# An attention and mixture-of-experts layer: router scores by tanh, one product for the group mask, normalised rows on VectorE

## The chip, the cores and the metric

The kernel runs on one core of a Trainium2 chip. The metric is the device time of one execution in microseconds (us). The engines of the core run their own instruction streams and meet at semaphores: TensorE (PE, with PEld for its weight loads), VectorE (DVE), ScalarE (ACT), GpSimd (POOL), and SyncE (SP), whose queue issues every DMA here.

## The reference, cut to what matters

The input `x` is 16 sequences of 256 tokens with 128 features, 4,096 tokens in all. The layer is an attention block and a block of 64 experts, each behind a normalisation that is modulated per sequence:

```python
h = layernorm(x) * (1 + ca) + sa
x = x + ga * attention(h, Wk, Wq, Wv)          # causal, softmax over 256
h = layernorm(x) * (1 + cb) + sb
x = x + gb * moe(h)

# in moe, per token:
scores = sigmoid(h @ gate_w.T) + gate_bias      # 64 experts in 8 groups of 8
group_scores = scores.reshape(T, 8, 8).max(-1)
group_mask = 4 best groups, repeated over their experts
topk_w, topk_i = top_k(scores * mask, 6)
comb[topk_i] = topk_w / (topk_w.sum() + 1e-8)
routed = sum over experts of comb * down(silu(gate(h)) * up(h))
shared = the same with two shared experts and weight 1
```

`layernorm(x)` is `(x - mean) / sqrt(var + 1e-5)`.

## The kernel before, in words

Tokens are worked in eight chunks of 512 (`CT`), each four tiles of 128 tokens (`TPC`) and two sequences (`BPC`). The kernel has a first part, a software pipeline over the chunks that ends with the expert weights of every token (`comb`), and a second part that runs the shared experts and then passes over pairs of experts, eight chunks to a pass. The change touches the first part alone.

The first part is a loop of `NC_ + 3` iterations on DVE (line 1049) with matching loops on PE (line 795), ACT (line 607) and POOL (line 441). Each engine's order is written out by hand. In iteration i DVE works on four chunks at once: `a = i+1` (first normalisation), `b = i-1` (softmax maxima, residual, second normalisation), `r = i-3` (routing steps 0 to 5) and `d = i-4` (routing steps 6 to 11). A full iteration, with all four, occurs for i = 4, 5 and 6.

- The first normalisation of chunk a: DVE takes statistics (L883, L889), adds eps (L895); POOL raises to the power -0.5 (`rstd`, L405); DVE makes `shift = -mean*rstd` (L900); ACT makes the rows `xn = rstd*x + shift`, four instructions of 128 columns (L501); PE transposes them (L664), ACT modulates them into `hT` (L492). The second normalisation of chunk b is the same, into `h2T`.
- The attention of chunk b: PE scores (L695 to L699), DVE maxima (L908) for its two sequences, ACT exponentials (L528), PE transposes (L706), ACT copies (L537), PE products (L718 to L721), DVE residual into `x_all` (L921).
- The router of chunk r: PE logits (L735), ACT `exp(-logit)` (L549), then on DVE step 0 adds 1 (L937), step 1 takes the reciprocal (L939), step 2 adds the bias (L943), step 3 takes the group maxima (L945), steps 4 and 5 mark the four best groups (L949, L952), step 6 multiplies scores and mask, one instruction for each of four tiles (L956), steps 7 and 8 find the six best and strike them (L963, L966), steps 9 to 11 sum and invert. Each step waits for `route_step` of the step before, so the order interleaves them with other work.
- POOL in iteration i: `rstd` for chunk i+1; `combine` (L434, L437) of chunk i-4, two products that end in `comb`; `rstd` for the second normalisation of chunk i-1; `wv_g` (L421); then `split_rows` of chunk i-2, a rounded copy (L410) and a difference (L412) of `h2T`.

After the loop DVE finishes the routing of chunk 7 (line 1108 on), while PE begins the shared experts. PE's shared pass takes the transposed `comb` of chunk 6 before its second chunk (L744) and so waits there for DVE's routing of chunk 6 and POOL's `combine`. SP's DMA issues are not touched.

Of the kernel before, what the change touches and what calls it, by code (L numbers as in the profile page):

```python
# [30 lines left out]
ALU = mybir.AluOpType  # L31
# [3 lines left out]
P = 128  # L35
# [8 lines left out]
NSH = 2  # L44
ROUTE_STEPS = 11
LIST = E + 2
# [15 lines left out]
def build(nc, x, cT, wmod, wqT, wkT, wv, gate_wT, gate_bias, w_gu, w_down, ga_dram, comb_dram, out):  # L62
    with ExitStack() as ctx:
# [26 lines left out]
        gate_sb = sb("gate_sb", [P, E])  # L90
        bias_sb = sb("bias_sb", [P, E])
        modT = sb("modT", [P, NMOD, BATCH])
        ga_row = sb("ga_row", [BATCH, D])
# [14 lines left out]
        rsum = sb("rsum", [P, TPC])  # L108
        shift = [sb(f"shift{n}", [P, TPC]) for n in (1, 2)]
        wv_g = [sb(f"wv_g{n}", [P, BPC, D]) for n in range(2)]  # L110
# [8 lines left out]
        grp_top = sb("grp_top", [P, TPC, 8])  # L119
        grp_rest = sb("grp_rest", [P, TPC, GROUPS + 8 - TOPG])  # L120
        masked = sb("masked", [P, TPC, E + 8 - TOPK])
        top = sb("top", [P, TPC, 8])
# [50 lines left out]
        rsum_done = sem("rsum_done")  # L173
        route_step = sem("route_step")
        up_copied = sem("up_copied")
        x_in = [sem(f"x_in{c}") for c in range(NC_)]
# [10 lines left out]
        rstd_done = [sem(f"rstd{n}_done") for n in (1, 2)]  # L187
        shift_done = [sem(f"shift{n}_done") for n in (1, 2)]
        xn_done = [sem(f"xn{n}_done") for n in (1, 2)]
# [14 lines left out]
        logit_mm = sem("logit_mm")  # L204
        logit_exp = sem("logit_exp")
        picked = sem("picked")
# [280 lines left out]
        def _(act_e):  # L487
# [57 lines left out]

            def router_exp(c):
                act_e.wait_ge(logit_mm, c + 1)
                wait(act_e, picked, c - 1)
                nc.scalar.activation(score[c % 2][:].rearrange("p t e -> p (t e)"), logit_ps[:, 0:TPC * E], ACT.Exp,  # L549
                                     scale=-1.0).then_inc(logit_exp, 1)  # L550

# [50 lines left out]
            nc.scalar.activation(silu_c[:], cT_sb[:], ACT.Exp, scale=-1.0).then_inc(expc_done, 1)  # L602
            normalised(0, 0)
# [44 lines left out]
        def _(pe):  # L648
# [81 lines left out]
            def router(c):  # L730

                pe.wait_ge(h2T_done, c + 1)
                wait(pe, logit_exp, c)
# [128 lines left out]
        def _(dve):  # L862
# [65 lines left out]
            def route(c, step):  # L928


                if step == 0:
                    dve.wait_ge(logit_exp, c + 1)
                else:
                    dve.wait_ge(route_step, ROUTE_STEPS * c + step)
                sc = score[c % 2][:]
                if step == 0:
                    ins = v.tensor_scalar(sc, sc, 1.0, None, ALU.add)  # L937
                elif step == 1:
                    ins = v.reciprocal(sc, sc)  # L939
                elif step == 2:  # L940
                    if c == 0:
                        dve.wait_ge(weights_in, 16 * 3)
                    ins = v.tensor_tensor(sc, sc, bias_sb[:].unsqueeze(1).broadcast_to([P, TPC, E]), ALU.add)  # L943
                elif step == 3:
                    ins = v.tensor_reduce(grp[:, :, 0:GROUPS], sc.rearrange("p t (g e) -> p t g e", g=GROUPS),  # L945
                                          AX_X, ALU.max)
                elif step == 4:
                    for t in range(TPC):
                        ins = v.max(grp_top[:, t, :], grp[:, t, :])  # L949
                elif step == 5:  # L950
                    for t in range(TPC):
                        ins = v.match_replace(grp_rest[:, t, :], grp_top[:, t, :], grp[:, t, :], 2 * BIG)  # L952
                elif step == 6:
                    wait(dve, comb_done, c)
                    for t in range(TPC):
                        ins = v.scalar_tensor_tensor(  # L956
                            out=masked[:, t, 0:E].rearrange("p (g e) -> p g e", g=GROUPS),
                            in0=grp_rest[:, t, 0:GROUPS].unsqueeze(2).broadcast_to([P, GROUPS, GE]), scalar=2 * BIG,
                            in1=sc[:, t, :].rearrange("p (g e) -> p g e", g=GROUPS),
                            op0=ALU.is_equal, op1=ALU.mult)  # L960
                elif step == 7:
                    for t in range(TPC):
                        ins = v.max(top[:, t, :], masked[:, t, :])  # L963
                elif step == 8:
                    for t in range(TPC):
                        ins = v.match_replace(rest[:, t, :], top[:, t, :], masked[:, t, :], 0.0)  # L966
                elif step == 9:
                    ins = v.tensor_reduce(wsum[:], top[:, :, 8 - TOPK:], AX_X, ALU.add)
                elif step == 10:
                    ins = v.tensor_scalar(wsum[:], wsum[:], 1e-8, None, ALU.add)  # L970
# [12 lines left out]
            variance_eps(0, 0)  # L983
            shifts(0, 0)
            dve.wait_ge(mod_mm, 2)
# [63 lines left out]
            for i in range(NC_ + 3):  # L1049
# [6 lines left out]
                if has_d:  # L1056
                    route(d, 6)
                if has_b:
                    maxima(b, 1)
                if has_d:  # L1060
                    route(d, 7)
                if has_a:
                    sum_stats(0, a)
                if has_d:
                    route(d, 8)
                if has_a:
                    mean_variance(0, a)
                if has_d:
                    route(d, 9)
                if has_a:  # L1070
                    variance_eps(0, a)
                if has_d:
                    route(d, 10)
                if has_b:
                    sum_inverses(b)
                if has_d:
                    route(d, 11)
                if i == 1:
# [6 lines left out]
                if has_a:  # L1085
                    shifts(0, a)
                if has_r:
# [12 lines left out]
                if has_r:  # L1100
                    route(r, 4)
                    route(r, 5)
                if has_b:
                    shifts(1, b)

# [4 lines left out]
            v.tensor_reduce(act_any[:, 0:1], comb_sum[:, 0:c], AX_X, ALU.max).then_inc(act_any_done, 1)  # L1110
            route(c, 6)
            dve.wait_ge(act_any_done, 1)
            v.tensor_scalar(act[:, 0:1], act_any[:, 0:1], 0.0, None, ALU.is_gt).then_inc(act_done, 1)
            route(c, 7)
# [3 lines left out]
            v.tensor_scalar(onehot[:], place_no[0:E, :], pos[:, 0:1], act[:, 0:1], ALU.is_equal,  # L1118
                            ALU.mult).then_inc(onehot_done, 1)
            route(c, 8)  # L1120
            route(c, 9)
            route(c, 10)
            route(c, 11)

# [91 lines left out]
```

## Time and profile before

| | before |
|---|---|
| median of 3 runs | 387.91 us (387.84 to 390.01) |
| span of the profiled execution | 381.4 us |
| median less that span | 6.5 us |
| PE busy | 334.8 us (88%) |
| DVE busy | 327.3 us (86%) |
| ACT busy | 228.5 us (60%) |
| POOL busy | 220.0 us (58%) |
| mean granted TensorE clock | 0.970 |

The span runs from the first to the last instruction of the profiled execution. That execution's own time is not listed by itself; what lies around its span is taken as the 6.5 us of the third row. The first part of the kernel is roughly the first 130 us of the span; PE's shared and expert work fills the rest almost without a gap. Where the text speaks of a pitch it means the time from the start of one instruction to the start of the next on the same engine: on DVE a record ends some 0.08 us after the next one has started.

### The profile page before, as it was taken

How to read it: one execution, taken by the hardware profiler on the slowest of the kernel's cores; microseconds unless marked ns; L12 is line 12 of the kernel's file. 1: busy time of each engine (PE TensorE's matmuls, PEld its weight loads, DVE VectorE, ACT ScalarE, POOL GpSimd, SP SyncE). 2: the span in 40 equal slices, each digit the busy share in tenths (PEclk: the TensorE clock that was granted, in tenths of full speed). 3: DMA queues.
4: the chain of work that ended last, by engine and by line, in shares of the span. 5: the costliest groups of instructions: out<-in, count | busy, mean ns of one | idle time of the engine just before them, and what ended most of it. 6: DMA issues, size and time to landing. Idle time of an engine off the chain costs nothing.

```text
span 381.4 us, 6261 instructions
## 1 busy us (share of the span) xinstructions
PE 334.8 (88%) x1598; PEld 256.6 (67%) x1598; DVE 327.3 (86%) x878; ACT 228.5 (60%) x484; POOL 220.0 (58%) x218
## 2 busy tenths in 40 slices
PE   3886887857856699999999999999999999999993
PEld 3565666745645465777777777777777777777661
DVE  2466799999989948999999999999999999999664
ACT  3367886866565376656566565656656565665461
POOL 3112445253525456867686776858687786868450
PEclk9999999998986899999999999999999999999998
DMA  6710000000001037929293855839385673938024
GB/s 167 210 49 0 1 3 14 2 15 15 14 2 27 15 91 167 217 46 214 40 216 83 172 129 112 183 69 215 85 172 118 123 168 72 217 74 170 0 83 137
DMA packets 24453, 37.24 MB, mean 98 GB/s; under 512 B 9952, under 2 KB 20336, under 8 KB 20976
## 3 DMA queue, kind: packets, MB, share of 16 engines
q1 hardware_dynamic: 24432, 37.00, 43.4%
q8 instruction: 8, 0.13, 0.2%
q14 instruction: 13, 0.11, 0.1%
HBM read 33.82 MB, written 3.17 MB: 97 GB/s over the span
## 4 chain that ended last, share of the span: by engine, by line
POOL 38%; issue 24%; DVE 17%; PE 8%; ACT 4%; SPq 3%; DMA 3%; POOLq 1%; DVEq 0%; ACTq 0%
POOL weighted L463 27%; POOL rstd L405 3%; DVE score L939 3%; POOL wd_lo L473 2%; POOL gu_lo L471 2%; DVE hidden L1022 2%; DVE masked L956 2%; ACT hid_hi L579 2%; DVE x_all L921 2%; PE bank L777 2%; DVE stats L883 2%; SPq L284 2%; POOL gu_lo L469 1%; DMA ga_all<-ga_dram 1%; DVE neg_max L908 1%
## 5 line engine op out<-in xcount | busy, mean ns | idle before, releaser
L463 POOL TENSOR_TENSOR weighted<-silu,comb_b 128x512 f32<-128x512 f32 x104 | 135.1, 1300 | 58.7 <-ACT silu L564 58.6
L757 PE MATMUL bank<-h_hi,gu_lo 128*128 128x512 f32 x224 | 94.6, 422 | 0.3 <-issue 0.3
L564 ACT ACTIVATE silu<-bank 128x512 f32<-128x512 f32 x112 | 67.0, 598 | 46.4 <-PE bank L759 46.1
L1027 DVE TENSOR_TENSOR hid_lo<-hidden,hid_hi 128x512 fp32r<-128x512 f32 x98 | 81.3, 830 | 11.0 <-ACT hid_hi L579 3.1
L758 PE MATMUL bank<-h_lo,gu_hi 128*128 128x512 f32 x224 | 88.7, 396 | 0.0
L579 ACT CAST hid_hi<-hidden 128x512 fp32r<-128x512 f32 x98 | 61.0, 622 | 46.2 <-DVE hidden L1022 45.8
L759 PE MATMUL bank<-h_hi,gu_hi 128*128 128x512 f32 x224 | 88.5, 395 | 0.0
L1022 DVE TENSOR_TENSOR hidden<-bank,weighted 128x512 f32<-128x512 f32 x104 | 70.7, 679 | 6.7 <-POOL weighted L463 6.5
L1034 DVE TENSOR_TENSOR acc<-bank,acc 128x512 f32<-128x512 f32 x106 | 71.6, 676 | 0.1
L757 PEld LDWEIGHTS bank<-h_hi,gu_lo 128*128 128x128 f32 x224 | 42.6, 190 | 25.3 <-DVE hidden L1022 13.4
L405 POOL TENSOR_TENSOR rstd<-var_eps,half_neg 128x4 f32<-128x4 f32 x16 | 16.1, 1008 | 58.9 <-DVE var_eps L895 58.8
L759 PEld LDWEIGHTS bank<-h_hi,gu_hi 128*128 128x128 f32 x224 | 42.5, 190 | 10.0
L758 PEld LDWEIGHTS bank<-h_lo,gu_hi 128*128 128x128 f32 x224 | 42.8, 191 | 6.4 <-issue 1.2
L771 PE MATMUL bank<-hid_lo,wd_hi 128*128 128x512 f32 x98 | 38.9, 397 | 0.6 <-DVE hid_lo L1027 0.6
L768 PE MATMUL bank<-hid_hi,wd_lo 128*128 128x512 f32 x98 | 38.7, 395 | 0.0
L769 PE MATMUL bank<-hid_hi,wd_hi 128*128 128x512 f32 x98 | 38.6, 394 | 0.0
L501 ACT ACTIVATE xn<-x_all,shift,rstd 128x128 f32<-128x128 f32 x64 | 26.5, 498 | 5.6 <-DVE shift L900 5.6
L771 PEld LDWEIGHTS bank<-hid_lo,wd_hi 128*128 128x128 f32 x98 | 18.4, 188 | 5.3 <-DVE hid_lo L1027 1.0
L768 PEld LDWEIGHTS bank<-hid_hi,wd_lo 128*128 128x128 f32 x98 | 18.4, 188 | 4.3 <-issue 0.3
L769 PEld LDWEIGHTS bank<-hid_hi,wd_hi 128*128 128x128 f32 x98 | 18.4, 188 | 4.0
L528 ACT ACTIVATE probs<-bank,neg_max 128x128 f32<-128x128 f32 (+1 forms) x32 | 13.1, 419 | 10.5 <-DVE neg_max L908 10.5
L664 PE MATMUL bank<-ident,xn 128*128 128x128 f32 x64 | 11.2, 304 | 8.7 <-ACT xn L501 8.7
(163 smaller groups left out, 499.2 us busy)
## 6 DMA issues: line engine op xcount, KB each, us to landing
comb_b<-comb_dram SPq DMA_DIRECT2D x52, 512.0 KB, 6.8
x_all<-x SPq DMA_DIRECT2D x8, 256.0 KB, 5.6
out<-y SPq DMA_DIRECT2D x8, 256.0 KB, 2.3
gu_raw<-w_gu SPq DMA_DIRECT2D x28, 64.0 KB, 3.9
ga_all<-ga_dram SPq DMA_DIRECT2D x1, 1024.0 KB, 4.8
comb_dram<-combT SPq DMA_DIRECT2D x8, 128.0 KB, 2.3
wd_raw<-w_down SPq DMA_DIRECT2D x26, 32.0 KB, 3.1
wmod_sb<-wmod SPq DMA_DIRECT2D x1, 384.0 KB, 4.3
```

The costliest lines, as they stand in the source:

```text
L463: nc.gpsimd.tensor_tensor(weighted[c % 2][:], silu[c % 2][:], comb_b[u][:, chunk_cols(c)], ALU.mult).then_inc(weighted_done, 1)
L564: nc.scalar.activation(silu[c % 2][:], gate_ps[c % 2][:], ACT.Silu).then_inc(silu_done, 1)
L579: nc.scalar.copy(hid_hi[c % 2][:], hidden[c % 2][:]).then_inc(high_done, 1)
L757: nc.tensor.matmul(dst[:], gu_lo[u][:, half, :], hi, start=True, stop=False)
L758: nc.tensor.matmul(dst[:], gu_hi[u][:, half, :], lo, start=False, stop=False)
L759: nc.tensor.matmul(dst[:], gu_hi[u][:, half, :], hi, start=False, stop=True).then_inc(done, 1)
L768: nc.tensor.matmul(dst[:], wd_lo[u][:], hi[:], start=True, stop=False)
L769: nc.tensor.matmul(dst[:], wd_hi[u][:], hi[:], start=False, stop=False)
L771: nc.tensor.matmul(dst[:], wd_hi[u][:], lo[:], start=False, stop=True).then_inc(down_mm, 1)
L1022: v.tensor_tensor(hidden[c % 2][:], up_ps[c % 2][:], weighted[c % 2][:], ALU.mult).then_inc(hidden_done, 1)
L1027: v.tensor_tensor(hid_lo[c % 2][:], hidden[c % 2][:], hid_hi[c % 2][:], ALU.subtract).then_inc(low_done, 1)
L1034: v.tensor_tensor(a, out_ps[c % 2][:], a, ALU.add).then_inc(acc_done, 1)
```

## The change

The router takes `tanh(logit/2)` in place of `exp(-logit)`; with `sigmoid(x) = 0.5*tanh(x/2) + 0.5` the score becomes one DVE instruction with a second operand `bias_half = gate_bias + 0.5`, made once. Routing has eleven numbered steps (0 to 10) in place of twelve, and is interleaved anew. The group mask becomes a compare on 32 values for each partition and one product over 256. The rows of both normalisations are made by DVE as `(x - mean)*rstd`, four instructions of 128 columns at the places where `shift` was computed; `shift` and ACT's rows are gone.

```diff
-ROUTE_STEPS = 11
+ROUTE_STEPS = 10
...
-            def normalised(k, c):
-                act_e.wait_ge(shift_done[k], c + 1)
-                wait(act_e, xnT_done[k], c)
-                for t in range(TPC):
-                    ins = nc.scalar.activation(xn[k][:, t, :], x_all[:, TPC * c + t, :], ACT.Identity,
-                                               bias=shift[k][:, t:t + 1], scale=rstd[k][:, t:t + 1])
-                ins.then_inc(xn_done[k], 1)
...
-                nc.scalar.activation(score..., logit_ps[:, 0:TPC * E], ACT.Exp, scale=-1.0).then_inc(logit_exp, 1)
+                nc.scalar.activation(score..., logit_ps[:, 0:TPC * E], ACT.Tanh, scale=0.5).then_inc(logit_tanh, 1)
...
                 if i >= 2:
-                    normalised(1, i - 2)
+                    expert_rows(i - 2)
                 if i >= 2:
-                    expert_rows(i - 2)
-                if i + 1 < NC_:
-                    normalised(0, i + 1)
-                if i >= 2:
-                    router_exp(i - 2)
+                    router_tanh(i - 2)
...
             def variance_eps(k, c):
                 dve.wait_ge(mean_done[k], c + 1)
-                wait(dve, xn_done[k], c)
...
-            def shifts(k, c):
+            def normalised_rows(k, c):
                 dve.wait_ge(rstd_done[k], c + 1)
-                v.scalar_tensor_tensor(out=shift[k][:], in0=mv[k][:, :, 0], scalar=-1.0, in1=rstd[k][:],
-                                       op0=ALU.mult, op1=ALU.mult).then_inc(shift_done[k], 1)
+                wait(dve, xnT_done[k], c)
+                for t in range(TPC):
+                    ins = v.tensor_scalar(xn[k][:, t, :], x_all[:, TPC * c + t, :], mv[k][:, t, 0:1],
+                                          rstd[k][:, t:t + 1], ALU.subtract, ALU.mult)
+                ins.then_inc(xn_done[k], 1)
...
                 if step == 0:
-                    ins = v.tensor_scalar(sc, sc, 1.0, None, ALU.add)
+                    ins = v.scalar_tensor_tensor(out=sc, in0=sc, scalar=0.5,
+                                                 in1=bias_half[:].unsqueeze(1).broadcast_to([P, TPC, E]),
+                                                 op0=ALU.mult, op1=ALU.add)
-                elif step == 1: ins = v.reciprocal(sc, sc)
-                elif step == 2: ins = v.tensor_tensor(sc, sc, bias_sb..., ALU.add)
+                elif step == 1: group maxima (was 3)
+                elif step == 2: max (was 4)
+                elif step == 3: match_replace (was 5)
+                elif step == 4:
+                    ins = v.tensor_scalar(grp_in[:], grp_rest[:, :, 0:GROUPS], 2 * BIG, None, ALU.is_equal)
+                elif step == 5:
+                    wait(dve, comb_done, c)
+                    ins = v.tensor_tensor(masked..., sc..., grp_in[:].unsqueeze(3).broadcast_to(...), ALU.mult)
-                elif step == 6: for t in range(TPC): scalar_tensor_tensor(masked[t], grp_rest[t], 2*BIG, sc[t], is_equal, mult)
+                steps 6 to 10: what 7 to 11 were
```

The new order of DVE's loop:

```diff
   maxima(b, 0)
-  route(d, 6)
+  route(d, 5)
   maxima(b, 1)
-  route(d, 7); sum_stats(0, a); route(d, 8); mean_variance(0, a); route(d, 9); variance_eps(0, a)
-  route(d, 10); sum_inverses(b); route(d, 11)
+  route(d, 6); sum_stats(0, a); route(d, 7); mean_variance(0, a); route(d, 8); variance_eps(0, a)
+  route(d, 9); sum_inverses(b); route(d, 10)
+  at i == 0: bias_half = bias_sb + 0.5
   route(r, 0)
-  shifts(0, a)
+  normalised_rows(0, a)
   route(r, 1); residual(b); route(r, 2); sum_stats(1, b); route(r, 3); mean_variance(1, b); variance_eps(1, b)
-  route(r, 4); route(r, 5); shifts(1, b)
+  route(r, 4); normalised_rows(1, b)
```

Behind the loop the same steps follow with their new numbers, and the old step 8 (now 7) of chunk 7 stays behind the one-hot of the expert list.

## Rows read from the trace of the kernel before

**Rows 1.** Busy time by engine in one stretch: us, busy us (count), clock, DMA.
```profile
71.00:84.00 13.00, 9.02 (x68) 7.67 (x68) 12.23 (x64) 9.34 (x27) 5.51 (x7) 1.00 0.06 13
```
**Rows 2.** Timeline of DVE, one full iteration: start, us, operation [idle before <-releaser].
```profile
69.44 0.17 DVE L895 TENSOR_SCALAR var_eps<-mean_var 128x4 f32<-128x4 f32 x1
...
69.81 0.26 DVE L937 TENSOR_SCALAR score<-score 128x256 f32<-128x256 f32 x1
70.73 0.68 DVE L900 SCALAR_TENSOR_TENSOR shift<-mean_var,rstd 128x4 f32<-128x4 f32 x1 [0.66 <-POOL rstd L405]
71.33 1.74 DVE L939 RECIPROCAL score<-score 128x256 f32<-128x256 f32 x1
72.99 1.02 DVE L921 SCALAR_TENSOR_TENSOR x_all<-bank,rsum,x_all 128x128 f32<-128x128 f32 x4
73.94 0.41 DVE L943 TENSOR_TENSOR score<-score,bias_sb 128x256 f32<-128x256 f32 x1
...
75.05 0.40 DVE L945 TENSOR_REDUCE grp<-score 128x32 f32<-128x256 f32 x1
...
75.77 0.17 DVE L895 TENSOR_SCALAR var_eps<-mean_var 128x4 f32<-128x4 f32 x1
75.85 0.38 DVE L949 MAX8 grp_top<-grp 128x8 f32<-128x12 f32 x4
...
77.06 0.68 DVE L900 SCALAR_TENSOR_TENSOR shift<-mean_var,rstd 128x4 f32<-128x4 f32 x1
77.66 0.61 DVE L908 TENSOR_REDUCE neg_max<-bank 128x1 f32<-128x128 f32 x2
78.19 1.69 DVE L956 SCALAR_TENSOR_TENSOR masked<-grp_rest,score 128x64 f32<-128x64 f32 x4
...
80.34 0.60 DVE L963 MAX8 top<-masked 128x8 f32<-128x66 f32 x4
...
82.81 0.17 DVE L895 TENSOR_SCALAR var_eps<-mean_var 128x4 f32<-128x4 f32 x1
```
**Rows 3.** Timeline of POOL in the same iteration.
```profile
70.66 0.73 POOL L434 TENSOR_TENSOR comb<-masked,rest 128x256 f32<-128x256 f32 x1
71.47 0.61 POOL L437 TENSOR_TENSOR comb<-comb,wsum 128x256 f32<-128x256 f32 x1
...
76.99 0.72 POOL L421 TENSOR_TENSOR wv_g<-wv_sb,ga_all 128x256 f32<-128x256 f32 x1
77.66 0.61 POOL L410 CAST h_hi<-h2T 128x512 fp32r<-128x512 f32 x1
78.35 1.31 POOL L412 TENSOR_TENSOR h_lo<-h2T,h_hi 128x512 fp32r<-128x512 f32 x1
```
**Rows 4.** Line 956, window 78 to 80.2: min/median/max ns, first and last start.
```profile
L956 DVE SCALAR_TENSOR_TENSOR masked<-grp_rest,score x4: 209/214/1289, 78.2 to 79.7; 128x64 f32<-128x64 f32 x4
```
**Rows 5.** Timeline of DVE behind the loop: a two-scalar tensor_scalar, a short copy.
```profile
141.52 1.42 DVE L1142 TENSOR_SCALAR onehot_new<-place_no,pos,new 64x66 f32<-64x66 f32 x1
...
144.06 0.21 DVE L1012 CAST wd_hi<-wd_raw 128x128 fp32r<-128x128 f32 x1
```
**Rows 6.** Timeline of POOL beside the first of these.
```profile
141.61 1.28 POOL L427 TENSOR_TENSOR hidden<-silu,up_sb 128x512 f32<-128x512 f32 x1 [0.94 <-ACT up_sb L570]
```
**Rows 7.** Timeline of DVE at iteration 3 and at iterations 8 and 9.
```profile
40.37 1.14 DVE L908 TENSOR_REDUCE neg_max<-bank 128x1 f32<-128x128 f32 x4
...
109.88 1.13 DVE L921 SCALAR_TENSOR_TENSOR x_all<-bank,rsum,x_all 128x128 f32<-128x128 f32 x4 [0.69 <-PE bank L721]
```
**Rows 8.** Timeline of ACT: exponentials of chunk 2, rows of one normalisation, a table load.
```profile
41.73 0.36 ACT L528 ACTIVATE probs<-bank,neg_max 128x128 f32<-128x128 f32 x1
...
73.08 1.64 ACT L501 ACTIVATE xn<-x_all,shift,rstd 128x128 f32<-128x128 f32 x4
...
122.18 1.28 ACT L564 ACT_TABLE_LOAD   x1
```
**Rows 9.** Timeline of PE behind the loop: transposes of the weights of chunk 6.
```profile
126.80 1.06 PE L744 MATMUL bank<-ident,comb 128*64 128x128 f32 x4 [3.20 <-POOL comb L437]
```

More of the change, by code:

```diff
@@ L108, in build @@
         rsum = sb("rsum", [P, TPC])
-        shift = [sb(f"shift{n}", [P, TPC]) for n in (1, 2)]
         wv_g = [sb(f"wv_g{n}", [P, BPC, D]) for n in range(2)]
@@ L174, in build @@
         route_step = sem("route_step")
+        bias_ready = sem("bias_ready")
         up_copied = sem("up_copied")
@@ L187, in build @@
         rstd_done = [sem(f"rstd{n}_done") for n in (1, 2)]
-        shift_done = [sem(f"shift{n}_done") for n in (1, 2)]
         xn_done = [sem(f"xn{n}_done") for n in (1, 2)]
@@ L544, in expert_rows, with router_tanh @@
                 modulate(h2T, xnT_ps[1], SB, CB, c).then_inc(h2T_done, 1)
-            def router_exp(c):
+            def router_tanh(c):
                 act_e.wait_ge(logit_mm, c + 1)
                 wait(act_e, picked, c - 1)
-                nc.scalar.activation(score[c % 2][:].rearrange("p t e -> p (t e)"), logit_ps[:, 0:TPC * E], ACT.Exp,
-                                     scale=-1.0).then_inc(logit_exp, 1)
+                nc.scalar.activation(score[c % 2][:].rearrange("p t e -> p (t e)"), logit_ps[:, 0:TPC * E], ACT.Tanh,
+                                     scale=0.5).then_inc(logit_tanh, 1)
             def comb_rows(c):
@@ L732, in router @@
                 pe.wait_ge(h2T_done, c + 1)
-                wait(pe, logit_exp, c)
+                wait(pe, logit_tanh, c)
                 for t in range(TPC):
@@ L936, in route @@
                 if step == 0:
-                    ins = v.tensor_scalar(sc, sc, 1.0, None, ALU.add)
-                elif step == 1:
[L939 to L944, printed above, removed]
+                    if c == 0:
+                        dve.wait_ge(bias_ready, 1)
@@ L945, in route @@
+                    ins = v.scalar_tensor_tensor(out=sc, in0=sc, scalar=0.5,
+                                                 in1=bias_half[:].unsqueeze(1).broadcast_to([P, TPC, E]),
+                                                 op0=ALU.mult, op1=ALU.add)
+                elif step == 1:
                     ins = v.tensor_reduce(grp[:, :, 0:GROUPS], sc.rearrange("p t (g e) -> p t g e", g=GROUPS),
                                           AX_X, ALU.max)
-                elif step == 4:
+                elif step == 2:
@@ L948, in route @@
                     for t in range(TPC):
                         ins = v.max(grp_top[:, t, :], grp[:, t, :])
-                elif step == 5:
+                elif step == 3:
                     for t in range(TPC):
                         ins = v.match_replace(grp_rest[:, t, :], grp_top[:, t, :], grp[:, t, :], 2 * BIG)
+                elif step == 4:
+                    ins = v.tensor_scalar(grp_in[:], grp_rest[:, :, 0:GROUPS], 2 * BIG, None, ALU.is_equal)
+                elif step == 5:
+                    wait(dve, comb_done, c)
+                    ins = v.tensor_tensor(masked[:, :, 0:E].rearrange("p t (g e) -> p t g e", g=GROUPS),
+                                          sc.rearrange("p t (g e) -> p t g e", g=GROUPS),
+                                          grp_in[:].unsqueeze(3).broadcast_to([P, TPC, GROUPS, GE]), ALU.mult)
@@ L953, in route @@
                 elif step == 6:
-                    wait(dve, comb_done, c)
                     for t in range(TPC):
[L956 to L960, printed above, removed]
+                        ins = v.max(top[:, t, :], masked[:, t, :])
@@ L961, in route @@
                 elif step == 7:
                     for t in range(TPC):
-                        ins = v.max(top[:, t, :], masked[:, t, :])
+                        ins = v.match_replace(rest[:, t, :], top[:, t, :], masked[:, t, :], 0.0)
                 elif step == 8:
-                    for t in range(TPC):
-                        ins = v.match_replace(rest[:, t, :], top[:, t, :], masked[:, t, :], 0.0)
+                    ins = v.tensor_reduce(wsum[:], top[:, :, 8 - TOPK:], AX_X, ALU.add)
@@ L967, in route @@
                 elif step == 9:
-                    ins = v.tensor_reduce(wsum[:], top[:, :, 8 - TOPK:], AX_X, ALU.add)
-                elif step == 10:
                     ins = v.tensor_scalar(wsum[:], wsum[:], 1e-8, None, ALU.add)
@@ L1060, in _ @@
                 if has_d:
-                    route(d, 7)
+                    route(d, 6)
                 if has_a:
@@ L1064, in _ @@
                 if has_d:
-                    route(d, 8)
+                    route(d, 7)
                 if has_a:
@@ L1068, in _ @@
                 if has_d:
-                    route(d, 9)
+                    route(d, 8)
                 if has_a:
@@ L1072, in _ @@
                 if has_d:
-                    route(d, 10)
+                    route(d, 9)
                 if has_b:
@@ L1076, in _ @@
                 if has_d:
-                    route(d, 11)
+                    route(d, 10)
+                if i == 0:
+                    dve.wait_ge(weights_in, 16 * 3)
+                    v.tensor_scalar(bias_half[:], bias_sb[:], 0.5, None, ALU.add).then_inc(bias_ready, 1)
                 if i == 1:
@@ L1119, in _ @@
                             ALU.mult).then_inc(onehot_done, 1)
+            route(c, 7)
             route(c, 8)
```

17 lines of the change are left out of this document (8 added, 9 removed).

## The prediction, as it was put on record

> **What bounds the kernel now.** I read the page's busy shares first (the table above): PE at 88% and DVE at 86% look alike, but they bound different parts. PE sets the expert passes, which the change does not touch, so all of its effect must come from the first 130 us or so. There I read the busy time of one full iteration of the loop: DVE is busy 12.23 of 13 us, PE 9.02 and ACT 9.34, POOL 5.51 [rows 1]. DVE is the bound of the full iterations. Last I read DVE's and POOL's timelines side by side, to see what DVE's time consists of [rows 2, 3]. The reader is to see three things. The iteration repeats every 13.37 us (82.81 less 69.44, the same step twice). The reciprocal of the scores alone takes 1.66 (71.33 to 72.99). And several DVE records are much longer than their work: a `shift` of 4 elements takes 0.68, ending with POOL's `comb` (70.66 + 0.73) or `wv_g` (76.99 + 0.72), and four 64-column products at 78.19 take 1.69, ending 0.2 after POOL's `h_lo` does (79.66). DVE and POOL exclude each other for some instructions. The instruction at 69.81, one input and 256 columns, took 0.26 while POOL was at its power step, so that step excludes nothing; the two products and the copies do.
>
> **The change on DVE, a full iteration.** I follow DVE from `var_eps` to the next one.
> 1. From the end of the second maxima (80.34) to `var_eps` (82.81), 2.47: top six, statistics, sums [rows 2]. Unchanged.
> 2. `var_eps` to `rstd` ready, 1.29 (69.44 to 70.73). DVE waited 0.66 of it. Step 0 grows from 0.26 to about 0.41 (the price of the 256-column two-input add at 73.94) and hides in that wait.
> 3. `shift` (0.60 by pitch) and reciprocal (1.66) go; four rows of 128 columns come. Their work by pitch: the copy of 128 columns at 144.06 took 0.21, some 0.13 by pitch [rows 5]; a scalar from memory adds a little, so 0.13 to 0.20 each. Whether they are excluded by POOL is the main question. The one instruction of their kind, a `tensor_scalar` with two per-partition scalars and just 66 columns, took 1.42 and ended 0.05 after a POOL product of 1.28 that had started behind it [rows 5, 6]. So I take them as excluded. Then the first row waits for `comb` L434 like `shift` did (0.60), one more meets L437, whose 0.61 starts at 71.47 [rows 3], and the rest takes what is left: 1.5. Bounds: 0.55 without exclusion, 1.75.
> 4. Group maxima move ahead of the residual: 0.32 (its 0.40 less the overlap of 0.08).
> 5. Residual to second `var_eps`: 2.78 before (72.99 to 75.77). The bias add (0.33) and the maxima (0.32) leave; steps 2 and 3, max and match, come in, which were 0.38 and about 0.65 behind `var_eps` and save their semaphore gaps among the statistics, 0.88 together. New: 3.01.
> 6. `var_eps` to second `rstd`: 1.29 (75.77 to 77.06). Before, 1.0 of it was filled by max and match; now only the compare of 32 values stands there, at most 0.2. DVE idles about 1 us. This is where part of the gain goes back for certain.
> 7. Rows of the second normalisation. POOL now runs `wv_g` (0.72), `h_hi` (0.61), `h_lo` (1.31) back to back, 76.99 to 79.66 [rows 3]. Before, `shift` met the first; of the four products at 78.19 one met the last, 1.289 long where the median is 0.214 [rows 4], and it must be the third: two pitches of about 0.13 reach 78.45, behind the start of `h_lo` at 78.35. So POOL gets its turn between two DVE instructions, and four rows in sequence meet all three. I take 2.8 (77.06 to 79.66, and one or two rows). Bounds: 0.55 and 3.0.
> 8. First maxima 0.53, group product one add's price 0.33, second maxima 0.53: 1.39.
>
> Sum: 2.47 + 1.29 + 1.5 + 0.32 + 3.01 + 1.29 + 2.8 + 1.39 = 14.07, against 13.37: **0.7 us slower** for each of the three full iterations, though 4.8 us of DVE work (0.60, 1.66, 0.33, 0.60, 1.62) left it. ACT loses two groups of rows of 1.64 [rows 8] each iteration, but it is not the bound: nothing. No DMA moves.
>
> **The other iterations.** Early on (i up to 3) DVE has no router and the chain runs through it. In iteration 1 the rows follow `wv_g` only: +0.5 over `shift`. In iteration 2 they take 2.8 in place of 0.60, +2.2 for the maxima at 40.37 [rows 7]; ACT took those exponentials only at 41.73 [rows 8], 0.8 after they could have started, so +1.9 arrives at the residual of chunk 2 (0.5 + 2.2 - 0.8). From there to the end of the maxima: 3.01 + 1.29 + 2.8 + 1.39 = 8.49, before 7.35 (72.99 to 80.34): +1.1. Together about +2.9 when the full iterations begin. They add 3 x 0.7 = 2.1. Iteration 7 has no first normalisation: +1.1 on the same segment, less 0.4 at its start, where the reciprocal goes but the residual soon waits for PE: +0.7. In iteration 8 the residual waits for PE already (0.69 idle [rows 7]), and its rows, with `h_hi` and `h_lo` alone in the way, end when ACT's rows would have ended: +0.3.
>
> **Behind the loop** DVE alone sets the time until chunk 6 is routed, for which PE waits 3.20 [rows 9]. One sequence of steps 0 to 3 lies in it: 1.74 of reciprocal, 0.26 and 0.41 become 0.41 [rows 2], and a semaphore gap or two go: -2.1. The four products become one: -0.2; PE then waits for DVE's flags of used experts, which come earlier too, an estimated 0.2. -2.5 in all. From there PE runs without a gap into the expert passes, and they shift as they are.
>
> 2.9 + 2.1 + 0.7 + 0.3 - 2.5 = **+3.5 us**. The sum is made on the execution with span 381.4; 6.5 lie around it to the median of 387.91, unchanged. Forecast: **391.4 us**.
>
> The Trainium skill, "SBUF — State Buffer", section "Who interferes with whom", has this as a rule: VectorE in a two-port mode and GpSimd take a shared port pair for a whole instruction, and the other fully blocks. By it moving rows from ScalarE to VectorE is the wrong way, and the sum stands as above; were it not to apply to these rows, rival C would. The trace's 1.42 for 66 columns agrees.
>
> **Rivals.**
> - **B, the rows slip through.** At 78.19 two products passed before `h_lo` took its turn. If each row is issued as quickly (0.13), the last row passes just before `h_lo`, and the maxima, which POOL does not hold, run beside it; the group product then waits for 79.66. Steps 7 and 8 end 3.45 after `rstd` in place of 4.19, 0.74 less. Full iterations cost -0.1, the early part +1.0, iterations 7 and 8 +0.3, the tail -2.5: 386.5. For it: the products at 78.19. Against: two scalars fetched from memory for each row, four rows, not two.
> - **C, faster: the rows are not held**, or hold POOL off. Then steps 3 and 7 are 0.8 to 1.35. If POOL is held off by a run of rows, the product passes as well and an iteration takes 12.4 (-0.95); if the rows read by one port, 12.6 (-0.8). Early part nothing, 3 x -0.9, iteration 7 -0.4, less waiting of the last rows -0.8, tail -2.5: 382 (380.8 to 383.5). For it: the work leaving DVE. Against: 1.42 and the third product.
> - **D, slower: tanh needs another table than exp.** ACT would load twice in each of eight iterations, 1.28 each [rows 8]; its place is between the exponentials and the scores. ACT is busy 9.34 of 13 [rows 1], loses 3.3 and would gain 2.6, so most hides; the load ahead of the exponentials is on the path where DVE's maxima arrive late. It decides if ACT has less than 1.28 idle there. At half of them, 8 x 1.28 = 10 on top of the forecast: 401. One load stands at the first silu; the trace has no tanh, so no row decides this.
>
> By the Trainium skill, "ScalarE: Activation LUTs", section "Table sets: the hidden batching unit", tanh is in the set of exp, and D costs nothing. No run here shows it yet; I leave D a small chance.
>
> **Numbers.** A (forecast) 0.45, own range 389.5 to 394; B 0.23, 385 to 388; C 0.24; D 0.08. The range 381 to 394 leaves out D, some of A's top and of C's bottom, 0.2 in all. A measurement of this kernel tells 1% (384.0, 391.8) from no change. Faster by over 1%: most of C, 0.20. Slower by over 1%: a bit under half of A, and D, 0.28. Within: 0.52.
>
> **What would show it.** `xn` records of DVE near 0.2 except two or three a group that end with a POOL record; DVE idle about 1 us before the second rows; the period of full iterations at 14.1 (A), 13.3 (B), 12.5 (C); PE's wait for chunk 6's weights some 2 us earlier against DVE's last rows; no third table load. I am wrong if rows show no long records, or if the residual waits for PE in full iterations, which would mean that DVE is no longer the bound.

## The result and the profile after

The changed kernel is slower: 392.28 us, median of 4 runs (391.39 to 392.93), against 387.88 of the four runs of before beside it. The ratio of the two kernels is 1.0165, with a 95% interval of 1.0111 to 1.0219. The ratio is an estimate from the fast runs of both kernels, those within 1.5% of the fastest of their kernel, and not the quotient of the two medians (1.011). A second set of runs of the changed kernel (below) gives 1.0170 (1.0111 to 1.0229).

The kernel before spreads more than its first runs showed. Three later sets of 19, 7 and 17 runs have medians of 384.08, 386.12 and 387.12 and lie between 382.22 and 391.27. The spread goes with TensorE's granted clock: the 18 of these runs with a mean clock of 0.965 or more took 382.2 to 384.8, the 7 with 0.940 or less 389.0 to 391.3. The runs of the changed kernel have 0.940 to 0.957; the runs of before with 0.944 to 0.957 took 385.0 to 388.2, so the changed kernel is slower at an equal clock too.

The profiled execution of the changed kernel took 391.39 us with a span of 389.2, so 2.2 us lie around the span. From the page, the busy times, and in 40 slices DVE and the clock of TensorE:

```profile
span 389.2 us, 6200 instructions
PE 338.1 (87%) x1598; PEld 258.6 (66%) x1598; DVE 330.3 (85%) x895; ACT 203.7 (52%) x420; POOL 220.9 (57%) x218
...
DVE  3576788988786975999999999999999999999674
...
PEclk9998999879896699999999999999999999999998
```

ACT lost 25 us of work (228.5 before) and DVE gained 3 (327.3 before), although the reciprocals, three of the four group products of an iteration and 16 shifts are gone from it. The span grew by 7.8 us. The page's groups name what came: 64 records with a mean of 572 ns, whose first of a group waits for `rstd`.

```profile
L888 DVE TENSOR_SCALAR xn<-x_all,mean_var,rstd 128x128 f32<-128x128 f32 x64 | 32.8, 572 | 14.3 <-POOL rstd L406 14.3
```

The timeline of DVE in one full iteration, the one that answers to [rows 2] (start, us, operation, idle before):

```profile
74.61 0.17 DVE L881 TENSOR_SCALAR var_eps<-mean_var 128x4 f32<-128x4 f32 x1
...
74.99 0.39 DVE L928 SCALAR_TENSOR_TENSOR score<-score,bias_half 128x256 f32<-128x256 f32 x1
75.91 1.95 DVE L888 TENSOR_SCALAR xn<-x_all,mean_var,rstd 128x128 f32<-128x128 f32 x4 [0.53 <-POOL rstd L406]
77.78 0.41 DVE L932 TENSOR_REDUCE grp<-score 128x32 f32<-128x256 f32 x1
78.11 1.11 DVE L910 SCALAR_TENSOR_TENSOR x_all<-bank,rsum,x_all 128x128 f32<-128x128 f32 x4
...
81.16 0.17 DVE L881 TENSOR_SCALAR var_eps<-mean_var 128x4 f32<-128x4 f32 x1
81.24 0.17 DVE L941 TENSOR_SCALAR grp_in<-grp_rest 128x32 f32<-128x32 f32 x1
82.46 2.89 DVE L888 TENSOR_SCALAR xn<-x_all,mean_var,rstd 128x128 f32<-128x128 f32 x4 [1.04 <-POOL rstd L406]
85.27 0.61 DVE L897 TENSOR_REDUCE neg_max<-bank 128x1 f32<-128x128 f32 x2
85.80 0.41 DVE L944 TENSOR_TENSOR masked<-score,grp_in 128x256 f32<-128x256 f32 x1
86.13 0.61 DVE L897 TENSOR_REDUCE neg_max<-bank 128x1 f32<-128x128 f32 x2
...
89.14 0.17 DVE L881 TENSOR_SCALAR var_eps<-mean_var 128x4 f32<-128x4 f32 x1
```

and POOL's beside it:

```profile
75.84 0.73 POOL L435 TENSOR_TENSOR comb<-masked,rest 128x256 f32<-128x256 f32 x1
76.65 0.61 POOL L438 TENSOR_TENSOR comb<-comb,wsum 128x256 f32<-128x256 f32 x1
...
82.39 0.72 POOL L422 TENSOR_TENSOR wv_g<-wv_sb,ga_all 128x256 f32<-128x256 f32 x1
83.06 0.61 POOL L411 CAST h_hi<-h2T 128x512 fp32r<-128x512 f32 x1
83.75 1.26 POOL L413 TENSOR_TENSOR h_lo<-h2T,h_hi 128x512 fp32r<-128x512 f32 x1
```

The iteration repeats after 14.53 us (74.61 to 89.14), 13.37 before. The second group of rows takes 2.89 and ends 0.34, one row's record, behind `h_lo` (83.75 + 1.26 = 85.01). The rows can be taken apart. One row is in a window that begins just before it; two rows are in the next windows:

```profile
82.46 0.74 DVE L888 TENSOR_SCALAR xn<-x_all,mean_var,rstd 128x128 f32<-128x128 f32 x1 [1.04 <-POOL rstd L406]
...
82.46 1.29 DVE L888 TENSOR_SCALAR xn<-x_all,mean_var,rstd 128x128 f32<-128x128 f32 x2 [1.04 <-POOL rstd L406]
...
83.67 1.68 DVE L888 TENSOR_SCALAR xn<-x_all,mean_var,rstd 128x128 f32<-128x128 f32 x2
```

The first row ends at 83.20, 0.09 behind `wv_g`; the second at 83.75, 0.08 behind `h_hi`; the third starts at 83.67 and does not end before `h_lo` has. The first row waited out `wv_g`, and `h_hi` and `h_lo` each had a turn between two rows. The first group of all runs beside an idle POOL and shows rows that meet nobody: four in 1.12, a pitch of 0.26 (three pitches and a last record of 0.34).

```profile
6.68 1.12 DVE L888 TENSOR_SCALAR xn<-x_all,mean_var,rstd 128x128 f32<-128x128 f32 x4 [1.21 <-POOL rstd L406]
```

### The profile page after: what moved, and what is told of

It reads as the page before. It is cut to its first block, busy times and chain, and to the rows that moved or that the text cites. A ratio compares the mean times of both kernels' runs of the same rounds, so it can differ in the third digit from the quotient of the medians.

```text
span 389.2 us, 6200 instructions
## 1 busy us (share of the span) xinstructions
PE 338.1 (87%) x1598; PEld 258.6 (66%) x1598; DVE 330.3 (85%) x895; ACT 203.7 (52%) x420; POOL 220.9 (57%) x218
## 4 chain that ended last, share of the span: by engine, by line
POOL 38%; issue 24%; DVE 17%; PE 9%; ACT 4%; SPq 3%; DMA 2%; POOLq 1%; DVEq 0%; ACTq 0%
POOL weighted L464 27%; DVE xn L888 4%; POOL rstd L406 3%; POOL wd_lo L474 2%; DVE x_all L910 2%; POOL gu_lo L472 2%; DVE hidden L1008 2%; DVE stats L870 2%; ACT hid_hi L571 2%; PE bank L764 2%; SPq L285 2%; POOL gu_lo L470 1%; DMA ga_all<-ga_dram 1%; DVE grp_rest L939 1%; PE bank L705 1%
## 5 line engine op out<-in xcount | busy, mean ns | idle before, releaser
L744 PEld LDWEIGHTS bank<-h_hi,gu_lo 128*128 128x128 f32 x224 | 42.2, 189 | 24.7 <-DVE hidden L1008 12.6
L888 DVE TENSOR_SCALAR xn<-x_all,mean_var,rstd 128x128 f32<-128x128 f32 x64 | 32.8, 572 | 14.3 <-POOL rstd L406 14.3
L670 PE MATMUL bank<-wv_g,hT 128*128 128x128 f32 x64 | 11.7, 340 | 16.1 <-POOL wv_g L422 16.1
L670 PEld LDWEIGHTS bank<-wv_g,hT 128*128 128x128 f32 x64 | 10.1, 240 | 18.0 <-issue 16.1
```

Of the source, the lines that this page charges most:

```text
L744: nc.tensor.matmul(dst[:], gu_lo[u][:, half, :], hi, start=True, stop=False)
L888: ins = v.tensor_scalar(xn[k][:, t, :], x_all[:, TPC * c + t, :], mv[k][:, t, 0:1], rstd[k][:, t:t + 1], ALU.subtract, ALU.mult)
```

## The experiments

The runs are named A to K. "Period" is the distance of equal steps in a full iteration, read as above. A to D, E to H and I to K are three sets on three chips, each beside its own runs of the kernel before (medians 384.08, 386.12 and 387.12). Ratios are to before in the same set; totals of two sets compare only to some 3 us, so between sets the ratios and the periods are the better guide.

**A. The change without its rows**: `shift` on DVE and the rows on ACT again, the rest as changed.

```diff
-                if has_b: normalised_rows(1, b)      # and normalised_rows(0, a)
+                if has_b: shifts(1, b)               # and shifts(0, a); ACT makes the rows
```

> The change without its rows: tanh, one group product and the new order stay, but DVE makes shift again and ACT the rows. Theory 'POOL holds the rows' (the loss is the rows' wait for POOL's products, 1.87 and 2.82 us by pitch per iteration): the router part by itself is a gain; a full iteration sums to 2.47 + 1.29 + 0.60 + 0.33 + 3.01 + 1.29 + 0.60 + 1.39 = 11.0 us against 13.37 before, and the tail gains 2.5, so 9 to 10 us below before, about 378, unless ACT or PE becomes the bound (then 380 to 384). Rival 'the new order loses' (the wait for rstd that steps 4 and 5 no longer cover, about 1 us in each iteration, is most of the loss): within 2 us of before.

373.52 us (4 runs), ratio to before 0.968 (0.959 to 0.977). The period is 11.04, the sum's number, in DVE's timeline:

```profile
70.12 0.17 DVE L899 TENSOR_SCALAR var_eps<-mean_var 128x4 f32<-128x4 f32 x1
71.42 0.68 DVE L913 SCALAR_TENSOR_TENSOR shift<-mean_var,rstd 128x4 f32<-128x4 f32 x1 [0.53 <-POOL rstd L408]
...
76.70 0.68 DVE L913 SCALAR_TENSOR_TENSOR shift<-mean_var,rstd 128x4 f32<-128x4 f32 x1 [1.04 <-POOL rstd L408]
77.83 0.41 DVE L968 TENSOR_TENSOR masked<-score,grp_in 128x256 f32<-128x256 f32 x1
...
81.16 0.17 DVE L899 TENSOR_SCALAR var_eps<-mean_var 128x4 f32<-128x4 f32 x1
```

The 1.04 of uncovered wait is there too, and the kernel is still 10.6 us faster than before, where 9 to 10 were expected: the new order is not what loses. The 378 of the expectation was counted from 387.9, and before has 384.08 in this set.

**B. The rows alone**: the kernel before, its `shift` replaced by the rows on DVE, old router and old order.

```diff
-                    shifts(0, a)            # and shifts(1, b); ACT's rows go
+                    normalised_rows(0, a)   # and normalised_rows(1, b)
```

> The kernel before with the rows alone moved to DVE, old router and old order. Theory 'POOL holds the rows': a full iteration is 13.37 + 1.27 (rows for shift, first normalisation) + 2.22 (second) less 1.0 that the four products no longer wait for h_lo, 15.9; with the early iterations 12 to 15 us slower than before, about 400 to 403. Rival 'the new order loses': rows cost their own work only, 4 x 0.26 each, two groups, less 1.2 of shift: 0.9 per iteration, 5 to 7 us slower.

401.65 us (4 runs), ratio 1.041 (1.032 to 1.051), period 15.78 against 15.9 expected. The waits are those of the changed kernel, 2.90 and 1.95 for the two groups, and the four products no longer wait (0.61 where one group took 1.69 in [rows 2]), since `h_lo` is over when they start:

```profile
71.34 2.90 DVE L885 TENSOR_SCALAR xn<-x_all,mean_var,rstd 128x128 f32<-128x128 f32 x4 [0.15 <-POOL rstd L403]
74.69 0.61 DVE L942 SCALAR_TENSOR_TENSOR masked<-grp_rest,score 128x64 f32<-128x64 f32 x4
...
79.52 1.95 DVE L885 TENSOR_SCALAR xn<-x_all,mean_var,rstd 128x128 f32<-128x128 f32 x4 [0.66 <-POOL rstd L403]
```

A and B together: the rows cost 15.78 - 13.37 = 2.41 us of period on the old router, and 14.53 - 11.04 = 3.49 on the new one. On the old one 1.0 of it comes back from the products.

**C. POOL's work reordered** in the changed kernel: `wv_g` ahead of the second `rstd`, the split of `h2T` behind DVE's maxima of the next chunk.

```diff
+                if i < NC_: gate_values(i)
                 if 1 <= i <= NC_: deviation(1, i - 1)
-                if i < NC_: gate_values(i)
                 if i >= 2:
+                    pool.wait_ge(max_done, BPC * min(i + 1, NC_))
                     split_rows(i - 2)
```

> The changed kernel with POOL's work reordered and nothing else: wv_g ahead of the second rstd, and the split of h2T held until DVE's second maxima of the next chunk, so no POOL product stands beside the second rows. Theory 'POOL holds the rows': the second rows fall from 2.82 to about 1.1 by pitch, records near 0.3 each, a full iteration from 14.5 to 12.7 to 12.9, total 8 to 11 us below the changed kernel, 381 to 384. Rival 'rows are slow by themselves' (two scalars from memory, whatever POOL does): the group stays above 2.5 and the time within 2 us of the changed kernel.

384.89 us (10 runs), level with before (0.999, 0.995 to 1.004), where the changed kernel has 1.0165 and 1.0170: 6 to 7 us less by the ratios, 7 to 8 by the medians. The rows themselves are untouched, but the second group takes 1.12. The first group now takes 2.38, for it meets `wv_g` as a third instruction, so the period is 13.17 and not 12.8:

```profile
75.87 2.38 DVE L889 TENSOR_SCALAR xn<-x_all,mean_var,rstd 128x128 f32<-128x128 f32 x4 [0.53 <-POOL rstd L406]
...
82.84 1.12 DVE L889 TENSOR_SCALAR xn<-x_all,mean_var,rstd 128x128 f32<-128x128 f32 x4 [1.04 <-POOL rstd L406]
```

```profile
75.81 0.73 POOL L435 TENSOR_TENSOR comb<-masked,rest 128x256 f32<-128x256 f32 x1
76.62 0.61 POOL L438 TENSOR_TENSOR comb<-comb,wsum 128x256 f32<-128x256 f32 x1
77.19 0.73 POOL L422 TENSOR_TENSOR wv_g<-wv_sb,ga_all 128x256 f32<-128x256 f32 x1
```

**D. The uncovered wait**: the changed kernel with step 3 (match) behind the second `var_eps`.

```diff
-                if has_r: route(r, 3)
                 if has_b:
                     mean_variance(1, b)
                     variance_eps(1, b)
-                if has_r: route(r, 4)
+                if has_r: route(r, 3); route(r, 4)
```

> The changed kernel with one step moved: step 3 (match) behind the second var_eps, where it fills part of DVE's wait for rstd. If the uncovered wait is a term of its own, a full iteration falls by 0.4 to 0.6 (14.5 to about 14.0) and the total by 2 to 4 us, to 388 to 390. If something else sets the second rstd or the rows' end, no difference.

389.67 us (10 runs), ratio 1.014 (1.010 to 1.018). That overlaps the changed kernel's 1.0170 (1.0111 to 1.0229), so the total does not show the gain by itself; the trace does. The period is 14.10 in place of 14.53, and DVE idles 0.36 before the second rows in place of 1.04:

```profile
69.70 2.90 DVE L888 TENSOR_SCALAR xn<-x_all,mean_var,rstd 128x128 f32<-128x128 f32 x4 [0.36 <-POOL rstd L406]
```

The wait is a term of its own, worth 0.43 us of an iteration where it is partly filled: a small part of the 3.49.

**E. The changed kernel again.**

> The changed kernel again, beside more runs of the kernel before on one chip. The spans of the two profiles differ by 7.8 us, the first medians by 4.4. If the profiles are typical, the ratio comes to 1.018 to 1.022 (7 to 8.5 us); if the first medians are, 1.011.

392.94 us (4 runs) against 386.12 (7 runs), ratio 1.0170 (1.0111 to 1.0229). The expected band was missed by 0.001 on the low side and the other theory's 1.011 is its lower edge; the interval holds both. Its profile has the same periods (14.53) and the same row records in the full iterations; its span is 391.3, 2.1 more than the first, and the last maximum of chunk 1 starts 2.5 later (34.84 against 32.30). So the first 35 us of the same program differ by that much from execution to execution, and spans of single profiles compare to some 2 us. In the two traces this goes with TensorE's clock: between 14 and 27 us it was 1.00 in the first profile and 0.76 in this one (last column but two), and the residual of chunk 0 waited 0.29 for PE there and 4.15 here.

```profile
14.00:27.00 13.00, 10.49 (x61) 9.36 (x62) 7.61 (x30) 5.15 (x15) 2.52 (x3) 1.00 0.26 94
...
14.00:27.00 13.00, 9.52 (x41) 7.77 (x41) 6.79 (x27) 4.01 (x14) 2.96 (x3) 0.76 0.27 95
...
28.90 1.13 DVE L910 SCALAR_TENSOR_TENSOR x_all<-bank,rsum,x_all 128x128 f32<-128x128 f32 x4 [4.15 <-PE bank L708]
```

Why the clock fell in one execution and not in the other stays open.

**F. POOL held at both groups**: C, and `combine` and `wv_g` wait for the rows of the first normalisation.

```diff
+                if i + 1 < NC_: pool.wait_ge(xn_done[0], i + 2)
                 if i >= 4: combine(i - 4)
                 if i < NC_: gate_values(i)
```

> As the run with POOL's order changed, and besides POOL holds combine and wv_g until the rows of the first normalisation are done, so that no POOL product stands beside either group of rows. Theory 'POOL holds the rows': both groups have records of 1.1 us in all, a full iteration 11.9 to 12.3 us (13.17 in that run), total 3 to 5 us less, 380 to 382. What is left above the 11.04 of the kernel with rows on ACT is the rows' own work. Rival 'the rows only moved the collision': the iteration stays at 13, since the held products now meet the group product or the score step.

380.70 us (4 runs), ratio 0.986 (0.981 to 0.992), period 11.90. Both groups take what they take alone:

```profile
72.74 1.11 DVE L891 TENSOR_SCALAR xn<-x_all,mean_var,rstd 128x128 f32<-128x128 f32 x4 [0.53 <-POOL rstd L406]
...
78.44 1.12 DVE L891 TENSOR_SCALAR xn<-x_all,mean_var,rstd 128x128 f32<-128x128 f32 x4 [1.04 <-POOL rstd L406]
```

Of the 3.49 us that the rows cost an iteration, 2.63 (14.53 less 11.90) were POOL's turns, taken away with no change to DVE's program; 0.86 is left over A. So POOL's turns are three quarters of what the rows add to A. In A the two `shift` instructions lose time to POOL themselves (0.68 each, where one that meets nobody takes 0.16), which is why so little is left; the rows' own work is two groups of 1.03 by pitch.

**G. Rows on ACT, with C's order of POOL.**

> Rows on ACT, the new router, and POOL's new order: a candidate that could beat all. If DVE still bounds the full iteration by its own work and by what POOL holds up, it falls from 11.04 to about 10.4 (shift no longer waits 0.5 for wv_g) and the total by 1 to 3 us to 371 to 373; if PE and ACT bound it, nothing changes (373.5).

369.95 us (4 runs), ratio 0.958 (0.953 to 0.964): better than both kernels by far, and 1% (3.6 us by the medians) below A. The period is 10.53; the second `shift`, which still ran into `wv_g` in A (0.68), takes 0.16.

**H. Rows with fewer scalars**, for their records alone: the first normalisation leaves out the mean (one scalar from memory), the second leaves out mean and `rstd` (two immediates). Its total of 423.48 (one run) says nothing: other experts are chosen and more passes run (129 `silu` instructions against 113).

```diff
-  v.tensor_scalar(xn, x, mean, rstd, ALU.subtract, ALU.mult)
+  k == 0: v.tensor_scalar(xn, x, rstd, None, ALU.mult)
+  k == 1: v.tensor_scalar(xn, x, 0.0, 1.0, ALU.subtract, ALU.mult)
```

> The changed kernel, its first normalisation leaving out the mean (rows = x * rstd, one scalar from memory) and its second leaving out mean and rstd (rows = x, two immediates); read for the rows' records alone. Where POOL stands aside a row with two scalars from memory takes 0.26 us by pitch. If the scalars are the price, one scalar gives about 0.19 and none 0.13; if the width is, all give 0.26.

The records by tile, of this run and of the changed kernel (min/median/max in ns):

```profile
L889 DVE TENSOR_SCALAR xn<-x_all,rstd x32: 274/281/749, 6.9 to 91.4; 128x128 f32<-128x128 f32 x32
L892 DVE TENSOR_SCALAR xn<-x_all x32: 213/630/1295, 31.7 to 124.8; 128x128 f32<-128x128 f32 x32
```

```profile
L888 DVE TENSOR_SCALAR xn<-x_all,mean_var,rstd x64: 332/345/1430, 6.7 to 126.3; 128x128 f32<-128x128 f32 x64
```

Undisturbed, a row takes 0.21 without a scalar, 0.28 with one and 0.34 with two: 0.06 to 0.07 for each. And rows without scalars, so close that two pass together, still wait for all three of POOL's instructions:

```profile
82.26 1.29 DVE L892 TENSOR_SCALAR xn<-x_all 128x128 f32<-128x128 f32 x2 [1.04 <-POOL rstd L406]
...
83.48 1.43 DVE L892 TENSOR_SCALAR xn<-x_all 128x128 f32<-128x128 f32 x2
```

There the third row slipped by and the fourth waited for `h_lo`.

**I. Only the first normalisation's rows on DVE.**

> The changed kernel with the rows of the second normalisation back on ACT and those of the first on DVE. If the two groups cost what their records say, the second group is the larger: a full iteration falls from 14.53 by 2.82 less the shift's 0.60, to 12.3, and total to about 381 to 383; the first group by itself then costs 1.27 over 11.04. If the loss came from the first group or from the order, it stays above 13.5.

376.82 us (4 runs), ratio 0.979 (0.971 to 0.987), period 12.30, just as the records say: 11.04 + 1.87 - 0.60. The total is 4 us below the range expected. By the starts of the last maxima, chunks 2 and 3 take 20.5 where the changed kernel takes 25.0, and iteration 7 takes 11.35 where it takes 13.60. The second group costs the larger part, 2.2 of the period.

**J. Four group products** in place of one, in A. The compare of 32 values stays and its result is unused.

> Rows on ACT, tanh, new order, but the group mask again as four products of 64 columns (the compare stays, its result unused). This gives the share of the one product in the router's gain. The four take 1.62 by pitch where one meets h_lo, the one takes 0.33: a full iteration of 12.3 in place of 11.04, total about 379 to 380 against 373.5. If the one product met h_lo as well, or the four no longer did, no difference.

381.72 us (10 runs), ratio 0.992 (0.987 to 0.997), period 12.32 (12.3 expected). The one product is worth 1.28 us an iteration and 8 us in all by the medians; it took 0.41 in A, and the four meet `h_lo` again:

```profile
76.58 1.69 DVE L969 SCALAR_TENSOR_TENSOR masked<-grp_rest,score 128x64 f32<-128x64 f32 x4
```

**K. G with D's step moved.**

> Rows on ACT, new router, POOL's new order (369.95), and step 3 moved behind the second var_eps to fill DVE's wait for rstd. If DVE still bounds, a full iteration falls from 10.53 by 0.4 to 0.6 to about 10.0 and the total by 1.5 to 3 us, to 367 to 368.5; if PE and ACT bound it by now, no difference.

369.54 us (6 runs), ratio 0.959 (0.954 to 0.965), the same as G within the spread of either (368.90 to 370.22 here, 369.56 to 370.26 in G); 367 to 368.5 was expected. The period is 10.2 in one iteration and 10.7 in the next ones. The idle time moved: the waits between 60 and 95 us show DVE's residual waiting for PE, which in G it did once.

```profile
DVE x_all L935 <- PE bank L725: 2.7, 3, 1.6
```

DVE is no longer the only bound at 10.5 us a period; ACT is busy 26.7 of 30 us there.

## Why the prediction was right and where it was wrong

The mechanism was right and its size was not. The forecast was a loss of 3.5 us, with a chance of 0.52 that it would stay within 1%; the measured loss is 1.65%, and 7.8 us by the two profiled spans. The steps that failed are the price of a row in step 3 (1.5 in the sum, 1.87 measured), the two terms outside the full iterations (+2.9 and +0.7 in the sum, +4.0 and +2.2 measured), and the 6.5 us added around the span (2.0 to 2.2 measured).

**Right: the bound and the mechanism.** DVE bounds the full iterations, and the rows wait for POOL's products. The forecast's case, in which each of POOL's instructions takes a turn between two rows, is what the records show, row by row; runs B and F bear it out from both sides. By the steps of the sum, after against forecast:

| step | forecast | after |
|---|---|---|
| 1 to `var_eps` | 2.47 | 2.48 |
| 2 `var_eps` to first `rstd` | 1.29 | 1.30 |
| 3 first rows | 1.5 (0.55 to 1.75) | 1.87 |
| 4 group maxima | 0.32 | 0.33 |
| 5 residual to `var_eps` | 3.01 | 3.05 |
| 6 `var_eps` to second `rstd` | 1.29 | 1.30 |
| 7 second rows | 2.8 | 2.81 |
| 8 maxima and product | 1.39 | 1.39 |
| period | 14.07 | 14.53 |

Step 6, the wait that the new order uncovers, is there in full (1.04 idle).

**Wrong: the price of a row (step 3).** I took the pitch of a 128-column copy, 0.13, plus "a little" for scalars, 0.13 to 0.20. It is 0.26: H shows 0.06 to 0.07 for each of the two scalars. The step was added up too low as well. From the first row to the end of the second `comb` product it is 1.35 (70.73 to 71.47 + 0.61, [rows 3]), and two rows follow; at my own price that is 1.61 to 1.75, not 1.5. With 0.26 it is 1.87, which is what was measured and lies above my upper bound of 1.75. Step 3 is 0.37 of the 0.46 by which the period is longer. Three iterations therefore cost 3.5 us (3 x 1.16), not 2.1.

**Wrong: where it starts (the 6.5 us around the span).** I added the forecast to a median of 387.91 and called the difference to the span "what lies around it". In the profiled execution after, 2.2 us lie around the span, and in all 43 later runs of before 2.0 to 2.2; the one of them with a span of 381.4 took 383.57. So the execution that the sum was made on took about 383.5, and the sum gave 387. That 391.4 came near 392.28 is luck, two errors that cancel: the cost was +7.8 by span, +3.5 in the sum, and the start was 4.4 too high.

**Wrong in size: the iterations outside the steady ones.** The start of the last maximum of a chunk gives them. Chunk 3: 57.28 against 53.27, +4.0 where I had +2.9. Chunk 7: 114.46 against 104.75, 9.7 late, 2.2 of it in iteration 7, where I had +0.7. Part of both is again the price of a row: in iteration 1 the rows take 1.43 by pitch in place of the 0.60 of `shift`, +0.8, where I had +0.5.

The other part is one that I did not consider, TensorE's clock. Iteration 7's products of probabilities and values ran with a granted clock of 0.50, 1.2 GHz, and started 0.43 apart; in the kernel before they ran at 1.00, 2.4 GHz, and started 0.22 apart (96.0 to 97.2). The residual waited 2.13 for them:

```profile
103.80:106.00 2.20, 2.20 (x12) 2.20 (x12) 0.30 (x1) 0.14 (x1) 1.04 (x2) 0.50 0.04 7
...
105.48 0.64 PE L708 MATMUL bank<-v_sb,probsT 128*128 128x128 f32 x2
...
106.22 1.13 DVE L910 SCALAR_TENSOR_TENSOR x_all<-bank,rsum,x_all 128x128 f32<-128x128 f32 x4 [2.13 <-PE bank L708]
```

Run E, the same program, shows what this costs. There the clock was back at 1.00 from the third pair of these products on (106.2 to 107.2), they started 0.22 apart, the residual waited 1.11, and iteration 7 took 12.58 (103.04 to 115.62) where it had taken 13.60 (100.86 to 114.46):

```profile
107.38 1.13 DVE L910 SCALAR_TENSOR_TENSOR x_all<-bank,rsum,x_all 128x128 f32<-128x128 f32 x4 [1.11 <-PE bank L708]
```

So 1.0 of the 2.2 is the clock. The rest, 1.2, is still above my 0.7: I let the residual come 0.4 earlier than before, and in E it comes just as late behind the last maximum as before (4.34 and 4.35).

In iteration 1 the products of `wv_g` took 1.93 where they had taken 1.13 before. PE had waited 2.02 for `wv_g` ahead of them, but it had waited 2.03 in the kernel before and kept its clock, so that wait alone does not explain it. The residual of chunk 1 came 0.6 later behind its maxima than before (4.97 against 4.33). The windows, before and after, with the granted clock as the last column but two:

```profile
27.00:42.00 15.00, 11.65 (x93) 10.19 (x91) 10.21 (x49) 10.23 (x30) 5.90 (x7) 1.00 0.01 2
...
27.00:42.00 15.00, 11.92 (x83) 10.15 (x82) 10.51 (x48) 6.81 (x19) 4.71 (x6) 0.89 0.00 1
```

Together the clock's share is an estimated 1.6 us of the 7.8 (1.0 and 0.6), and another execution has another one, as E shows.

**Behind the loop** I had -2.5. The last rows of chunk 7 end 10.4 later than before (126.64 against 116.28) and the first split product of the expert passes starts 7.2 later (154.79 against 147.61): -3.2. PE waits 1.59 for chunk 6's weights where [rows 9] has 3.20. From there nothing changed but 0.6.

Sum of what was measured: 4.0 + 3.5 + 2.2 + 0.7 - 3.2 + 0.6 = 7.8.

**The rivals.** The letters here are the prediction's. B (the rows slip through, 386.5) fell: in run H even rows at a pitch of 0.13 let each of POOL's three instructions in between, and one row more slips by. C (not held, 382) fell as a forecast, but run F is its case made by hand: 380.70, with a period of 11.90 where C had 12.4 to 12.6. D (a table for tanh) fell: the trace after has the same two table loads as before, one at the start and one at the first silu. The Trainium skill's rule of sets ("ScalarE: Activation LUTs", "Table sets: the hidden batching unit"), by which D costs nothing, agrees with that. The Trainium skill's rule of the shared port pair ("SBUF — State Buffer", "Who interferes with whom") agrees with the rows: the loser waits to the end of an instruction, 0.74, 0.63 and 1.4 us for a row of 0.34.

**The chances.** I gave 0.28 to slower by over 1% and 0.52 to no change; it was slower by 1.6 to 1.7%. The number that decided was the size of the sum, not its sign. It was too small where I estimated and had no row: the price of a row with two scalars, and the iterations outside the steady ones. The tail gained more than I had (-3.2 for -2.5), which hid some of it.

## What to carry to other kernels

Moving work between engines is priced by whom it will run beside, not by the busy share that it leaves: four rows of 0.26 us cost 2.8 because three POOL instructions stood behind the same `rstd`, while ACT's groups of four took 1.64 to 1.71 in the profiles of before, A and G, beside a POOL product or not, on an engine that did not set the period. Where an instruction must run beside another engine's products, reorder those (gate values before the wait, the split behind the maxima): some 7 us for this in C and 3.6 in G. A change of three parts deserves three runs: two of its parts, the router and the order, were worth 10 to 11 us together, and the third, the rows, took all of it back and 6 to 8 more.

A single profile is one execution. Before a forecast is added to a median, ask what the execution behind the profile took and at what clock it ran.

## What was not expected of the hardware

A per-partition scalar from memory costs a short `tensor_scalar` 0.06 to 0.07 us each (0.21, 0.28, 0.34 for 128 columns). The exclusion is taken up anew for every instruction: in the groups of rows beside a waiting POOL, one row passed between two of POOL's instructions, and at most two where the rows had fewer than two scalars. And the power step, which held nothing up in [rows 2], can itself be stretched: in A it took 2.03 and in E 1.88, in place of 1.01, while DVE filled 1,024 columns and cast and subtracted two tiles. No run took that apart.

```profile
22.15 2.03 POOL L408 TENSOR_TENSOR rstd<-var_eps,half_neg 128x4 f32<-128x4 f32 x1
```

```profile
22.26 0.91 DVE L1093 MEMSET acc<- 128x1024 f32 x1 [0.16 <-issue]
```
